# Value products of two batches in three fp32r passes, in a gated cross-attention block

**Profiler page.** One profiled execution on the slowest core, in us unless ns is written; L12 is line 12 of the kernel. 1 busy time (PEld: TensorE's weight loads), 2 busy tenths in 40 slices (PEclk: granted clock), 3 DMA queues, 4 the chain that ended last, 5 costly groups with the idle time before them and its releaser, 6 DMA issues.

```text
span 1581.7 us, 18594 instructions
## 1 busy us (share of the span) xinstructions
PE 1568.7 (99%) x7360; PEld 1246.3 (79%) x7360; DVE 851.4 (54%) x1285; ACT 489.3 (31%) x728; POOL 221.1 (14%) x256
## 2 busy tenths in 40 slices
PE   9999999999999999999999999999999999999999
PEld 9955666666588888888888888888888888888887
DVE  5445445545598777987778886753222212222121
ACT  5533323323344422543233442223222101212110
POOL 1333222222212300113002120003000000000000
PEclk9999999999999999999999999999999999999999
DMA  9677857576633453316423443174311492111132
GB/s 366 233 245 246 263 186 233 177 221 228 226 140 113 174 206 114 113 74 226 150 103 114 145 188 140 39 202 172 134 40 47 147 294 104 43 51 41 47 128 85
DMA packets 106517, 245.14 MB, mean 155 GB/s; under 512 B 10048, under 2 KB 44992, under 8 KB 104896
## 3 DMA queue, kind: packets, MB, share of 16 engines
q1 hardware_dynamic: 79136, 157.96, 30.8%
q0 software_dynamic: 22400, 77.61, 13.0%
q10 hardware_dynamic: 4896, 8.39, 1.4%
HBM read 157.91 MB, written 86.02 MB: 154 GB/s over the span
## 4 chain that ended last, share of the span: by engine, by line
PE 95%; DMA 3%; DVE 1%; ACT 0%; issue 0%; SPq 0%; POOL 0%; ACTq 0%; POOLq 0%
PE ps_s L783 11%; PE ps_s L785 11%; PE ps_s L784 11%; PE ps_o L783 10%; PE ps_o L785 10%; PE ps_o L784 10%; PE ps_t L784 3%; PE ps_t L783 3%; PE ps_t L785 3%; PE ps_w L838 3%; PE ps_o L826 3%; PE ps_w L826 2%; PE ps_o L838 2%; PE ps_w L783 2%; PE ps_w L785 2%; PE ps_w L784 2%
## 5 line engine op out<-in xcount | busy, mean ns | idle before, releaser
L783 PE MATMUL ps_o<-v_hi,pt_hi 128*128 128x512 f32 x512 | 205.5, 401 | 1.2 <-DVE v_stage L1318 1.2
L783 PE MATMUL ps_s<-m_hi,x_hi 128*128 128x512 f32 x512 | 200.6, 392 | 0.4 <-DVE m_lo L1293 0.4
L785 PE MATMUL ps_o<-v_hi,pt_lo 128*128 128x512 f32 x512 | 200.1, 391 | 0.0
L785 PE MATMUL ps_s<-m_hi,x_lo 128*128 128x512 f32 x512 | 199.5, 390 | 0.0
L784 PE MATMUL ps_o<-v_lo,pt_hi 128*128 128x512 f32 x512 | 199.5, 390 | 0.0
L784 PE MATMUL ps_s<-m_lo,x_hi 128*128 128x512 f32 x512 | 199.3, 389 | 0.0
L1399 DVE TENSOR_TENSOR w_lo<-w_raw,w_hi 128x1024 fp32r<-128x1024 f32 x32 | 39.2, 1225 | 149.6 <-ACT w_hi L1099 149.6
L783 PEld LDWEIGHTS ps_s<-m_hi,x_hi 128*128 128x128 f32 x512 | 96.1, 188 | 29.9 <-issue 9.7
L785 PEld LDWEIGHTS ps_o<-v_hi,pt_lo 128*128 128x128 f32 x512 | 96.1, 188 | 21.1
L785 PEld LDWEIGHTS ps_s<-m_hi,x_lo 128*128 128x128 f32 x512 | 96.1, 188 | 20.1
L783 PEld LDWEIGHTS ps_o<-v_hi,pt_hi 128*128 128x128 f32 x512 | 96.2, 188 | 20.0 <-issue 2.0
(11 more groups left out here) (164 smaller groups left out, 2849.4 us busy)
## 6 DMA issues: line engine op xcount, KB each, us to landing
v_scratch<-v_stage POOLq DMA_DIRECT2D x96, 256.0 KB, 5.6
m_raw<-m_scratch SPq DMA_DIRECT2D x12, 2048.0 KB, 7.9
v_raw<-v_scratch SPq DMA_DIRECT2D x12, 2048.0 KB, 9.9
w_raw<-w SPq DMA_DIRECT2D x44, 512.0 KB, 3.8
m_scratch<-m_stage POOLq DMA_DIRECT2D x48, 384.0 KB, 5.6
wo_ring<-wo SPq DMA_DIRECT2D x32, 512.0 KB, 5.7
wq_ring<-wq_t SPq DMA_DIRECT2D x24, 512.0 KB, 4.3
acc<-x SPq DMA_DIRECT2D x16, 512.0 KB, 11.4
```

The costliest lines, as they stand in the source:

```text
L783: pe.matmul(ps, w_hi_ap, m_hi_ap, start=first, stop=False)
L785: return pe.matmul(ps, w_lo_ap, m_hi_ap, start=False, stop=final)
```

**Starting point.**

| | before |
|---|---|
| time, median of two runs | 1586.32 us |
| the profiled execution, time | 1584.05 us |
| the profiled execution, span | 1581.7 us |
| TensorE matmul (PE) busy | 1568.7 us, 99% |
| TensorE weight load (PEld) busy | 1246.3 us, 79% |
| VectorE (DVE) busy | 851.4 us, 54% |
| ScalarE (ACT) busy | 489.3 us, 31% |
| GpSimd (POOL) busy | 221.1 us, 14% |
| chain that ended last | PE 95%, DMA 3%, DVE 1% |
| DRAM read, written | 157.91 MB, 86.02 MB |
| granted TensorE clock, mean | 1.00 of full speed |

**Reference program.**

```python
q = (LN(x) @ Wq + bq).reshape(B, L, 8, 4, 128)        # B = 4, L = 512, HID = 1024
k, v = split(ctx @ Wkv + bkv)                          # 64 keys for each batch
attn = softmax(einsum('blkgd,bmkd->bkglm', q, k) / sqrt(128))
o = einsum('bkglm,bmkd->blkgd', attn, v).reshape(B, L, 4096)
x = x + tanh(g0) * (o @ Wo + bo)
x1, x2 = split(LN(x) @ w12.T + b12)
out = x + tanh(g1) * ((silu(x1) * x2) @ w3.T + b3)
```

**Modification.** A value turn of before is one batch's values of one kv head against the output weights of two heads: two fp32 matmuls, each over 64 columns of the array. A turn of after is two batches' values (128 columns) against the weights of one head: three fp32r passes. So the weights and the values are now split into high and low parts on ScalarE and VectorE, in rings of four units of 256 KB; a slice of three 64-wide blocks (batch of the pair, its fellow, the first one again) lets the two heads of a pair use the batches in either order. Key products of head groups 1 to 3 are all taken by VectorE, and nearly all value products by ScalarE. Keys and values share one ring of seven stages. In each part the value turns come ahead of the key turns; 16 value turns go into the first key products, and the weave has thirteen steps. Token transposes of a next batch and of the second layer norm come one step later. Keys go to DRAM for each turn and come back in one to eight transfers.

```diff
-WEAVE = ((0, 8, 0, 8), (0, 8, 0, 8), (10, 4, 10, 4), (12, 4, 0, 4),
+WEAVE = ((4, 4, 4, 4), (4, 4, 4, 4), (6, 4, 6, 4), (4, 4, 0, 4),
          (5, 4, 5, 4), (5, 4, 5, 4), (4, 4, 4, 4), (4, 4, 0, 4),
-         (6, 4, 6, 4), (6, 4, 6, 4), (8, 8, 0, 8), (0, 8, 0, 8))
+         (6, 4, 6, 4), (6, 4, 6, 4), (4, 6, 4, 6), (0, 6, 0, 4), (0, 6, 0, 4))
+FIRST_VALUES = 16
...
-W_RING = 2
-V_SLOTS = 5
-M_SLOTS = 3
+WQ_RING = 3
+WO_RING = 4
+SLOTS = 7
...
-    return [("V", sg, k, half, b) for k in range(KC) for half in range(2) for b in range(BATCH)]
+    return [("V", sg, k, half, u, pair) for k in range(KC) for half in range(2) for u in range(2)
+            for pair in range(PAIRS)]
...
-            parts[n, part] = with_bias(keys[:m]) + values[:v]
+            parts[n, part] = values[:v] + with_bias(keys[:m])
...
-    if 3 <= at < 3 + T and 1 <= b < BATCH:
-        return "L2", b - 1, at - 3
-    first = n - (SG * T - 2)
+    if 4 <= at < 4 + T and 1 <= b < BATCH:
+        return "L2", b - 1, at - 4
+    first = n - (SG * T - 1)
...
-                if b == 0:
-                    pe.wait_ge(values_in[g % 2], 16 * (g // 2 + 1))
-                    pe.wait_ge(wo_in[unit % W_RING], 16 * (unit // W_RING + 1))
+                pe.wait_ge(values_ready, g + 1)
+                pe.wait_ge(wo_ready, unit + 1)
                 free_bank(turn)
-                for u in range(2):
-                    mm = pe.matmul(on(turn)[u * KEYS:(u + 1) * KEYS, :], values_sb[:, g % 2, b * KEYS:(b + 1) * KEYS],
-                                   wo_ring[:, unit % W_RING, u, :], start=True, stop=True)
-                mm.then_inc(w_ready, 1)
+                both = slice(u, u + 2)
+                three_pass(on(turn)[:, :],
+                           values_hi[:, g % 2, pair, both, :].rearrange("p u m -> p (u m)"),
+                           values_lo[:, g % 2, pair, both, :].rearrange("p u m -> p (u m)"),
+                           wo_hi[unit % WO_RING][:, :], wo_lo[unit % WO_RING][:, :], True, True).then_inc(w_ready, 1)
...
+            def split_wo_hi(unit):
+                act.wait_ge(wo_in[unit % WO_RING], 16 * (unit // WO_RING + 1))
...
+                nc.scalar.activation(wo_hi[unit % WO_RING][:, :], wo_raw[unit % WO_RING][:, :], ACT.Copy)\
+                    .then_inc(wo_hi_ready, 1)
...
+            def split_wo_lo(unit):
+                s = unit % WO_RING
+                dve.wait_ge(wo_hi_ready, unit + 1)
+                nc.vector.tensor_tensor(wo_lo[s][:, :], wo_raw[s][:, :], wo_hi[s][:, :].bitcast(F32), ALU.subtract)\
+                    .then_inc(wo_ready, 1)
...
                 if i == SG:
                     wait_m0_stored(sp)
-                sp.dma_start(m_raw[:, :, :, :], m_dram[b - 1, sg]).then_inc(m_in, 16)
+                    wait_stored(sp)
+                source = m_dram[sg, :, :, :, b - 1].rearrange("h k p c m -> p h k (c m)")
+                to = m_raw[:, :, :, :].rearrange("p h (k c) m -> p h k (c m)", c=2)
+                if b % 2 == 0:
+                    sp.dma_start(to, source).then_inc(m_in, 128)
+                else:
+                    for u in range(2):
+                        for k in range(MC // 2):
+                            sp.dma_start(to[:, u::2, k, :], source[:, 1 - u::2, k, :]).then_inc(m_in, 16)
...
-                if n < NS and at_step == SG * T - T and b + 1 < BATCH:
+                if n < NS and at_step == SG * T - T + 1 and b + 1 < BATCH:
```

More of the change, by code:

```diff
@@ L102, in woven_parts @@
     keys = [turn for sg in range(1, SG) for turn in key_turns(sg)]
-    values = [turn for sg in range(SG) for turn in value_turns(sg)]
+    values = [turn for sg in range(SG) for turn in value_turns(sg)][FIRST_VALUES:]
     parts = {}
@@ L113 @@
 WOVEN = woven_parts()
-FIRST_KEYS = with_bias(key_turns(0))
+FIRST = with_bias(key_turns(0))
+for _n in range(FIRST_VALUES // 4):
+    _after = FIRST.index(("M", 0, SH - FIRST_VALUES // 4 + _n, MC // 2 - 1)) + 1
+    FIRST[_after:_after] = value_turns(0)[4 * _n:4 * _n + 4]
 def token_step(n):
     b, at = divmod(n, SG * T)
-    if 3 <= at < 3 + T and 1 <= b < BATCH:
-        return "L2", b - 1, at - 3
-    first = n - (SG * T - 2)
+    if 4 <= at < 4 + T and 1 <= b < BATCH:
+        return "L2", b - 1, at - 4
+    first = n - (SG * T - 1)
     b, t = divmod(first, SG * T)
@@ L140, in bank_turns @@
     n = 0
-    for turn in FIRST_KEYS:
+    for turn in FIRST:
         put(turn, n % 5)
         n += 1
-        if turn[0] == "M" and turn[2] % 2 == 1 and turn[3] == MC // 2 - 1:
-            for tokens in token_turns("L1", 0, turn[2] // 2):
+        if turn[0] == "M" and turn[2] < T and turn[3] == MC // 2 - 1:
+            for tokens in token_turns("L1", 0, turn[2]):
                 put(tokens, n % 5)
@@ L170, with stage_places, store_of, wo_units @@
 AT = {turn: n for n, turn in enumerate(TURNS)}
[L171 to L176, removed]
 def by_act(turn):
-    if turn in WOVEN_AT:
-        return WOVEN_AT[turn] % 2 == 0
-    return turn[0] in ("K", "M", "L1", "L2")
+    if turn[0] == "V":
+        return turn not in BY_DVE
+    return turn[0] in ("K", "L1", "L2") or (turn[0] == "M" and turn[1] == 0)
 def by_dve(turn):
-    if turn in WOVEN_AT:
-        return WOVEN_AT[turn] % 2 == 1
+    if turn[0] == "V":
+        return turn in BY_DVE
     return turn[0] in ("C", "M", "L1", "L2", "A", "F")
+BY_DVE = {turn for part in WOVEN.values() if all(other[0] == "V" for other in part)
+          for turn in part if turn[5] == 1}
+def stage_places():
+    numbers = {}
+    for turn in FIRST + [turn for n in range(len(WEAVE)) for part in range(2) for turn in WOVEN[n, part]]:
+        if turn[0] == "V" or (turn[0] == "M" and turn[1] >= 1):
+            numbers.setdefault(store_of(turn), len(numbers))
+    return numbers
+def store_of(turn):
+    return turn[:4] if turn[0] == "V" and turn[5] == 0 else turn
+STORE_AT = stage_places()
+def wo_units(turns):
+    out = []
+    for turn in turns:
+        if turn[0] == "V" and turn[5] == 0:
+            out.append(((turn[1] * KC + turn[2]) * 2 + turn[3]) * 2 + turn[4])
+    return out
 ACT_TURN, DVE_TURN = {}, {}
@@ L243, in build @@
         wq0_sb = at("wq0_sb", [P, SH, HID], F32, 96 * KB)
[L244 to L251, removed]
+        m0_stage = [at(f"m0_stage{s}", [P, MC // 2, BATCH - 1, 2, KEYS], F32, (32 + 6 * s) * KB)
+                    for s in range(M0_SLOTS)]
+        bo_first = at("bo_first", [P, HID], F32, 172 * KB)
+        wq_ring = [at(f"wq_ring{s}", [P, HALF], F32, (144 + 2 * s) * KB) for s in range(WQ_RING)]
+        wo_raw = [at(f"wo_raw{s}", [P, HALF], F32, (150 + 2 * s) * KB) for s in range(WO_RING)]
+        wo_lo = [at(f"wo_lo{s}", [P, HALF], F32R, (150 + 2 * s) * KB) for s in range(WO_RING)]
+        stage_at = (160, 162, 164, 168, 170, 172, 174)
+        m_stage = [at(f"m_stage{s}", [P, BATCH - 1, 2, KEYS], F32, stage_at[s] * KB) for s in range(SLOTS)]
+        v_stage = [at(f"v_stage{s}", [P, HALF], F32, stage_at[s] * KB) for s in range(SLOTS)]
+        values_hi = at("values_hi", [P, 2, PAIRS, 3, KEYS], F32R, 194 * KB)
+        keys_sb = at("keys_sb", [P, 2, CTX], F32, 197 * KB)
+        values_raw = at("values_raw", [P, 2, PAIRS, 3, KEYS], F32, 199 * KB)
+        values_lo = at("values_lo", [P, 2, PAIRS, 3, KEYS], F32R, 199 * KB)
         wkv_hi = at("wkv_hi", [P, KV_RING, HID], F32R, 0)
@@ L304, in build @@
         row_sum = small("row_sum", [P, 2, SH])
+        wo_hi = [at(f"wo_hi{s}", [P, HALF], F32R, (158, 166, 180)[s] * KB) for s in range(WO_RING - 1)]
+        wo_hi.append(at("wo_hi3", [P, HALF], F32R, top[0]))
         ps_w = [bank("ps_w0"), bank("ps_w1")]
@@ L340, in build @@
         wq0_in = [sem(f"wq0_in{h}") for h in range(SH)]
-        wq_in = [sem(f"wq_in{s}") for s in range(W_RING)]
-        wo_in = [sem(f"wo_in{s}") for s in range(W_RING)]
+        wq_in = [sem(f"wq_in{s}") for s in range(WQ_RING)]
+        wo_in = [sem(f"wo_in{s}") for s in range(WO_RING)]
         sb_stored = sem("sb_stored")
@@ L345, in build @@
         m0_stored = [sem(f"m0_stored{s}") for s in range(M0_SLOTS)]
-        m_stored = [sem(f"m_stored{s}") for s in range(M_SLOTS)]
-        v_stored = [sem(f"v_stored{s}") for s in range(V_SLOTS)]
+        stage_stored = [sem(f"stage_stored{s}") for s in range(SLOTS)]
         m_in = sem("m_in")
@@ L435, in wait_all, with wq_unit, wo_unit, next_values @@
                     eng.wait_ge(counted, max(taken))
-        def m_store(sg, h, c2):
+        def wq_unit(sg, h, c2):
             return ((sg - 1) * SH + h) * 2 + c2 // 2
[L441 to L448, removed]
+        WQ_UNITS = (SG - 1) * SH * 2
+        def wo_unit(sg, k, half, u):
+            return ((sg * KC + k) * 2 + half) * 2 + u
+        WO_UNITS = SG * KC * 4
+        def next_values(turn):
+            _, sg, k, half, u, pair = turn
+            g = value_group(sg, k) + 1
+            return g if (k % 2, half, u, pair) == (1, 0, 0, 0) and g < GROUPS else None
+        def loads_of(i):
+            return 1 + i // SG % 2
```

(250 more changed lines are left out.)

130 lines of the change are left out of this document (58 added, 72 removed).

**Predicted.** The prediction took TensorE to bound the woven stretch, so changes to its time count nearly in full. It summed 1586 - 23 - 4 + 3 + 13 = 1575 us, range 1559 to 1592 us.

**Outcome.** Slower: a run takes 2.1% more time than it did.

The changed kernel takes 1619.59 us (median of two runs, 1618.29 and 1620.89) against 1586.32 us: the ratio is 1.021, with an interval from 1.0166 to 1.0254. It is slower by 33 us. The profiled execution has a span of 1616.5 us, 34.8 us more than before.

The account below looks back on a forecast made before the run.

Parts of the forecast that it names:

- the forecast without the shift: Whole kernel, leaving out the 13 us for later tokens: 23 us and 4 us saved, 3 us charged.
- A value turn of three passes saves 23 us: Woven stretch: 128 value turns fall from 0.86 to 0.68 us each, 110 to 87 us on TensorE.
- 4 us of old idle time come back: Woven stretch: smaller units and mixed parts recover 4 us of TensorE idle time, 5.3 us in three slices.
- 3 us go for stages and late loads: Added off TensorE's path: a charge of 3 us for full stages and late loads.
- VectorE did fit: With splits and all later key products added, VectorE needs about 18 us of a 23 us step.
- waits for stages of keys: Three slices before the change: 5.3 us of idle TensorE, mostly waits for weight rows and key stages.
- The tokens' later place stalls TensorE: Start of each next batch: late x_lo and m_lo splits stall TensorE 4 to 5 us, 13 us over three batches.
- The first reload of keys as the strongest way to a slower kernel: First key reload, after every store and in small pieces, lands late; token stalls and full stages double: 1595 us.

**Why the prediction was wrong.**

The main cause: along with the thirteenth woven step, the token transposes and the statistics of the next batch were moved one step later, and at each of the three changes of batch TensorE then waits for VectorE and runs slow behind the wait. That costs 38.2 us in the trace. With the shift alone in the old kernel the time rose from 1587.07 to 1625.53 us; with the shift and the thirteenth step taken out of the changed kernel it was 1582.56 us. Even so the rest of the change gains only 4.5 us, where the forecast without the shift came to 24 us.

Point by point, against the forecast of 1575 us:

- **A value turn of three passes saves 23 us: right for the turn.** It fell from 0.86 to 0.68 us, and there are 128 of them; how much of that reached the kernel's time is the next point.
- **4 us of old idle time come back, and 3 us go for stages and late loads: wrong.** Of the 23 us, 16.5 were lost ahead of step 13. The start of step 0 came 16.1 us later, where 16 value turns of 0.68 us explain 10.9 us; TensorE's waits ahead of it came to 6.4 us, where they were 2.1 us. The woven steps gained 22.6 us, where 128 turns of 0.86 us less 112 of 0.68 us make 33.9 us. The window of these steps after, and then before, shows TensorE idle for 19.3 us (327.00 - 307.67), where it was idle for 5.8 us (349.00 - 343.17):

```profile
105.00:432.00 327.00, 307.67 (x1359) 250.91 (x1358) 216.52 (x410) 160.59 (x269) 97.18 (x181) 0.99 0.63 213
```

```profile
89.00:438.00 349.00, 343.17 (x1533) 219.14 (x1532) 179.06 (x303) 109.26 (x211) 89.87 (x145) 1.00 0.69 227
```

  VectorE did fit, as forecast, with 217 of 327 us busy. By the traces the 5.8 us of before were waits for weight rows from DRAM (3.5 us), for value products that were taken late (1.2 us) and 1.1 us without a named cause; waits for stages of keys, which the forecast named, are not among them. The 19.3 us of after are waits for VectorE's evictions of the attention's output (4.8 us), for key products (4.5 us) and value products (3.2 us) taken late, for splits of the output weights (2.6 us), and 4.2 us without a named cause. With half of the key products given back to ScalarE, TensorE was idle in these steps for 17.5 us, and for 16.8 us in a kernel whose woven steps were left as they are.
- **The tokens' later place stalls TensorE, 4 to 5 us for each of three batches, 13 us: the mechanism right, the term mis-sized by three.** It cost 38.2 us, 12 to 13 us a batch. In the changed kernel the first wait of a batch made its step 5.7 to 6.5 us longer, and the wait for the fourth token tile, behind the next splits of v into high and low parts (v_lo), one of 3.0 to 3.4 us: 27.6 us over three batches. Two things were missing from the term. The statistics moved too, into the step that already ends with v_lo splits; with only them put back in the third and fourth batch, the wait ahead of the first scores fell from 5.5 to 1.1 us, and by the starts of the steps the two waits together lengthened these batches by 4.3 and 4.7 us, within the 4 to 5 us of the forecast: it priced the tokens alone. And the slow clock behind the waits makes the next steps longer, by 2.0 us after the first wait and 1.5 to 1.7 us after the second: 10.7 us over three batches. Together 38.3 us.
- **The first reload of keys as the strongest way to a slower kernel: not what happened.** The change to the second batch, with that reload, costs 13.2 us, the others 12.3 and 12.6 us; and with the shift and the thirteenth step undone and the reloads kept, all three take the time of before to 0.01 us.
- **The range of 1559 to 1592 us** failed with the term of the tokens: with 38 us for 13 us the same sum gives 1600 us; the 13.5 us lost ahead of step 13 beyond the 3 us charged, the 4 us that did not come back, and 3.0 us in the feed-forward, for which the sum had no term, bring it to 1621 us, against 1619.59 us measured.

What stays open: which of the new parts (splits of the weights, full stages, late loads) makes the 16.5 us in and ahead of the woven steps, and why the feed-forward at the end takes 3.0 us longer (one wait of 3.1 us for x2s_lo, and a drop of the clock). Neither was tried by itself.

**What to carry to other kernels.**

A pipeline step that moves brings its companions along: read what else its engine does in the step where it lands. Here one step less of slack put 9.4 us of splits and statistics on VectorE onto TensorE's path, though VectorE was only about half busy over the whole execution. An extra step in one phase should not shift the work of the next phase; it paid to squeeze the last twenty value turns into the old steps, as the kernel of 1582.56 us did. And a wait of some microseconds on TensorE is to be priced with the slow matmuls that follow it.

**What the runs showed of the hardware.**

Behind each wait of 5.5 us, and also behind waits of about 3 us, TensorE worked at half of its full clock (granted clock 0.50) for some microseconds: matmuls of 128x512 began 0.43 us apart, and 0.23 us apart again later. In the changed kernel a wait of 2.7 us in the woven steps, for a key product to be taken, was followed by it too. The Trainium skill, page "TensorE: Matmul & The Clock Gate", section "Part 1: The HAM clock gate", gives two levels, 1.2 GHz and 2.4 GHz, and idling as what brings the lower one. The trace agrees on the lower level: 512 columns in 0.43 us are 1.2 GHz. In the kernel with only the statistics of two batches put back, a wait of 1.1 us at the same place left the clock at full. The length of a wait alone does not decide it: ahead of one and the same value turn (at about 257 us), a wait of 2.3 us in that kernel was followed by the lower clock, and one of 2.6 us in the kernel with half of its key products on ScalarE was not.
